# Rotating the queries of the last slots on VectorE, flipping them first, and fewer filler flips at the end

**Profile.** One profiled execution on the slowest core, in us unless ns is written; L12 is line 12 of the kernel. 1 busy time (PEld: TensorE's weight loads), 2 busy tenths in 40 slices (PEclk: granted clock), 3 DMA queues, 4 the chain that ended last, 5 costly groups with the idle time before them and its releaser, 6 DMA issues.

```text
span 328.3 us, 6614 instructions
## 1 busy us (share of the span) xinstructions
PE 310.8 (95%) x1910; PEld 263.2 (80%) x1910; DVE 284.2 (87%) x621; ACT 241.9 (74%) x877; POOL 226.4 (69%) x350
## 2 busy tenths in 40 slices
PE   6998799989998999999999999999999999889986
PEld 5475678878876898889888888889888888777765
DVE  4898798999889998899889998999889988978773
ACT  3897799858685777678787777677887777667631
POOL 5899959888885788487785788488776776344210
PEclk9999999999999999999999999999999999999997
DMA  7901502201000010001000100001000000000000
GB/s 234 329 3 65 175 3 66 65 16 34 1 2 1 26 41 1 2 17 50 0 0 19 46 3 0 0 16 48 0 0 0 33 2 0 2 1 33 2 0 32
DMA packets 7081, 11.23 MB, mean 34 GB/s; under 512 B 912, under 2 KB 5392, under 8 KB 7056
## 3 DMA queue, kind: packets, MB, share of 16 engines
q1 hardware_dynamic: 6480, 9.62, 9.0%
q0 software_dynamic: 288, 1.05, 1.0%
q10 hardware_dynamic: 288, 0.26, 0.2%
HBM read 9.88 MB, written 1.05 MB: 33 GB/s over the span
## 4 chain that ended last, share of the span: by engine, by line
PE 69%; DVE 10%; ACT 8%; POOL 6%; issue 5%; DMA 1%; SPq 0%; DVEq 0%; POOLq 0%; ACTq 0%
PE ps_tr L1143 7%; PE ps_pT L1143 6%; PE ps_o L1138 4%; PE ps_s L1138 4%; PE ps_s L1140 4%; PE ps_s L1139 4%; PE ps_q L1138 3%; PE ps_o L1140 3%; PE ps_o L1139 3%; PE ps_q L1140 3%; PE ps_q L1139 3%; ACT probs L672 3%; PE ps_pT L1139 3%; PE ps_pT L1140 3%; PE ps_pT L1138 3%
## 5 line engine op out<-in xcount | busy, mean ns | idle before, releaser
L672 ACT ACTIVATE probs<-ps_s,sbias,qscale 128x256 f32<-128x256 f32 x124 | 68.7, 562 | 37.9 <-DVE sbias L898 37.1
L763 DVE TENSOR_TENSOR pT_lo<-ps_pT,pT_hi 128x512 fp32r<-128x512 f32 x64 | 43.7, 683 | 7.1 <-ACT pT_hi L545 7.0
L262 POOL TENSOR_TENSOR qrot<-qprod 128x256 f32<-128x256 f32 x30 | 22.1, 738 | 39.5 <-DVE qprod L794 39.1
L545 ACT ACTIVATE pT_hi<-ps_pT 128x512 fp32r<-128x512 f32 x64 | 38.0, 598 | 6.7 <-PE ps_pT L1143 6.7
L1143 PE MATMUL ps_pT<-ident,probs 128*128 128x128 f32 x256 | 38.5, 274 | 3.2 <-DVE probs L927 2.7
L794 DVE TENSOR_TENSOR qprod<-ps_q,q_tab 128x1024 f32<-128x1024 f32 x32 | 39.1, 1221 | 1.7 <-PE ps_q L1140 0.8
L469 POOL TENSOR_TENSOR probs<-probs,rsums_pool 128x512 f32<-128x512 f32 x31 | 32.8, 1059 | 10.3 <-DVE rsums_pool L1095 10.3
L1138 PE MATMUL ps_s<-kT_lo,qT_hi 128*128 128x256 f32 x128 | 38.8, 303 | 0.4 <-DVE qT_lo L763 0.2
L891 DVE TENSOR_REDUCE ps_o<-ps_s 128x2 f32<-128x512 f32 x60 | 38.7, 688 | 0.5 <-PE ps_s L1140 0.5
L1143 PEld LDWEIGHTS ps_pT<-ident,probs 128*128 128x128 f32 x256 | 30.4, 140 | 10.8 <-DVE probs L927 4.0
L1140 PE MATMUL ps_s<-kT_hi,qT_hi 128*128 128x256 f32 x128 | 36.1, 282 | 0.0
(11 more groups left out here) (232 smaller groups left out, 986.2 us busy)
## 6 DMA issues: line engine op xcount, KB each, us to landing
w_raw<-in_weights SPq DMA_DIRECT2D x9, 512.0 KB, 4.9
x_ln<-in_x SPq DMA_DIRECT2D x8, 128.0 KB, 2.0
w_hi<-in_weights POOLq DMA_DIRECT2D x2, 512.0 KB, 6.4
x_res<-in_x SPq DMA_DIRECT2D x8, 128.0 KB, 2.0
out<-later_tokens SPq DMA_DIRECT2D x8, 128.0 KB, 1.9
ctx_raw<-in_ctxT SPq DMA_DIRECT2D x6, 128.0 KB, 2.1
w_raw<-in_weights SPq DMA_DIRECT2D x2, 256.0 KB, 4.5
ffn_in_w<-in_experts_in SPq DMA_DIRECT2D x1, 136.0 KB, 5.7
```

The lines of the kernel that those rows point to most:

```text
L545: return a_.activation(dst, src, ACT.Copy)
L672: ins = a_.activation(probs[:, h, :], ps_s[h // 2][:, (h % 2) * KEYS:(h % 2 + 1) * KEYS], ACT.Exp, bias=sbias[:, h:h + 1], scale=qscale[:, ...
L763: return v_.tensor_tensor(dst, src, hi.bitcast(F32), ALU.subtract)
```

**Timings so far.**

- median of 3 runs: 328.81 us (328.79 to 329.4)
- the profiled execution: 330.07 us, span 328.3 us
- PE busy: 310.8 us, 95%
- DVE busy: 284.2 us, 87%
- ACT busy: 241.9 us, 74%
- POOL busy: 226.4 us, 69%
- share of PE in the chain that ended last: 69%
- waits of PE from 284 to 298 us: DVE probs L927 1.8 us in 2, ACT agT L545 0.2 us in 1
- granted clock 318 to 320, 321 to 324, 325 to 326 us: 1.00, 0.50, 1.00

**Computes.**

```python
q = _rms_norm((draft @ Wq.T).reshape(bsz, draft_len, H, HD), q_norm_w).transpose(0, 2, 1, 3)
k = _rms_norm((kv_in @ Wk.T).reshape(bsz, total_len, KVH, HD), k_norm_w).transpose(0, 2, 1, 3)
q = _rope(q, draft_position_ids)     # x * cos + rotate_half(x) * sin
k = _rope(k, full_position_ids)
scores = jnp.einsum('bhqd,bhkd->bhqk', q, k) * SCALE
probs = jax.nn.softmax(scores, axis=-1)
attn = jnp.einsum('bhqk,bhkd->bhqd', probs, v)
x = x + attn.transpose(0, 2, 1, 3).reshape(bsz, draft_len, H * HD) @ Wo.T
# then: router softmax, top 2 of 8 experts, silu, and their gated sum
x = x + _L0_ffn_ref(_layernorm(x, axis=-1), router_w, down_w, up_w)
```

**Modification.** In slots 28 and 29 (`GROUPS - KV <= n < GROUPS - 2`) GpSimd no longer rotates the queries of the next group. VectorE does it, right behind the two rotary products and ahead of the reciprocals and the scaling of the first two heads' probabilities. In the same slots TensorE flips the queries ahead of the first two heads' probabilities. In the last slot four filler flips stand where twelve stood.

```diff
+        def quick_turn(n):
+            return GROUPS - KV <= n < GROUPS - 2
...
     # GpSimd
-                if n + 1 < GROUPS:
+                if n + 1 < GROUPS and not quick_turn(n):
                     q_add(g + 1)
...
     # VectorE
                     q_products(g + 1, p if s < 3 else 1 - p)
+                if quick_turn(n):
+                    dve.wait_ge(s_qprod, g + 2)
+                    rotate(v_, qrot, qcos, qsin).then_inc(s_qrot, 1)
...
     # TensorE
                 if n == TAIL_TO - 1:
-                    keep_busy(12, ps_s[0])
+                    keep_busy(4, ps_s[0])
...
-                if n < GROUPS:
+                if n < GROUPS and not quick_turn(n):
                     p_flip(g, 0)
...
                     q_flip(g + 1)
+                if quick_turn(n):
+                    p_flip(g, 0)
```

**After the run.** The kernel needs nearly the same time, 0.5% more.

The changed kernel is slower. It took 330.61 us (329.83 to 333.1, 11 runs) against 329.33 us for the kernel before in the same runs (328.51 to 329.54, 11 runs). The ratio is 1.005, with a 95% interval of 1.0033 to 1.0068, which is 1.1 to 2.2 us. The ratio is on record with its interval.

What follows compares the result with a forecast made beforehand. The prediction took TensorE to set the time where the change acts. It summed +0.95 us for slots 28 and 29, -0.9 us at the tail and +0.2 us for the clock to 329.0 us, range 328.3 to 329.9 us.

Steps and rivals of the forecast that it cites:

- Slot 28: Query flip can't start before 287.34 us, when ScalarE has copied agT; both flips run behind it, output products +0.44 us.
- Slot 29: Output products also need aT_lo, which moves by 0.72 us from 296.32 to about 297.05 us: +0.5 us.
- The earlier query flip: Slots 28 and 29: brings nothing, because ScalarE copies qT_hi only behind its squares, at 288.28 and 296.75 us.
- The tail: Kernel's end: with four fillers for twelve, the gated activations' flip starts at 323.2 instead of 324.12 us: about -0.9 us.
- the lower clock: At the end, work brought forward may partly meet 1.2 GHz, giving back 0.1 to 0.4 us; 0.2 in the sum.
- The forecast's own way to a slower kernel: Fewer fillers keep 1.2 GHz to the end; tail saves only 0.4 us, two slots cost 0.5 to 0.6 each: 329.6 us.

Runs made afterwards that it cites:

- second trace: The kernel before, unchanged, run and traced once more: 329.39 us against 329.67, ratio 0.9996 (0.9981 to 1.0011); its recorded execution took 329.86 us.
- first trace: The kernel before, unchanged, as profiled first, the trace the prediction was read from: its recorded execution took 330.07 us.

**Why the prediction was wrong.**

The prediction was 329.0 us, no change, in a range of 328.3 to 329.9 us; the measured time is 330.61 us, 1.28 us over before by the medians. It set two slots that cost 0.95 us against a tail that gives back 0.9 us, 0.2 us of it lost again to the clock.

**The main cause of the measured outcome** is the later restart of TensorE in slots 28 and 29, above all because VectorE's rotation of the queries makes the probabilities and, in slot 29, the low half of the attention (aT_lo) late. From slot 28's query products to slot 30's it took 17.30 us in the kernel before (second trace), 18.45 us in the changed kernel and 18.47 us with the change of the two slots alone. With the rotation alone, in the old order of the flips, it took 18.36 us, 1.06 us more than before; with the new order alone it took 18.01 us, 0.71 us more. The two overlap: in slot 28 either is enough for most of the cost, in slot 29 the rotation sets it (0.76 us alone, against 0.29 us by the order alone). By whole times the rotation alone took 0.35% more than before (0.17 to 0.53%) and so did the change of the two slots with all twelve fillers (0.14 to 0.56%), while four fillers alone moved the time by 0.06% (-0.08 to 0.21%).

**Slot 28: right.** The query flip was to wait for ScalarE's copy of agT, with the probabilities' flip behind it, at +0.44 us. The trace shows the stop of 1.67 us ended by that copy and a slot longer by 0.44 us. The forecast also said that TensorE stopped only ahead of the probabilities' flip; the trace of before has a further stop of 0.16 us, ahead of slot 28's query flip, ended by that same copy. This changes nothing in its sum. With the new order alone the slot grew by 0.42 us, with the rotation alone by 0.30 us: either part is enough to move the output products, by the second flip put behind the late one.

**Slot 29: the right mechanism, mis-sized.** The output products were to wait for the low half of the attention (aT_lo), at +0.5 us. It was 0.72 us. The prediction allowed 0.25 us of slack, from the end of aT_lo at 296.32 us to the output products at 296.57 us in the chain of waits. The timeline has those products start at 296.47 us, and after the change they start 0.15 us behind aT_lo's end (297.98 against 297.83 us). So aT_lo had no slack, and all of the delay that the rotation puts on VectorE came through. With the rotation alone the slot grew by 0.76 us as well. The earlier query flip brought nothing, as forecast: ScalarE's copy of its result (qT_hi) starts 3.60 us behind the query products of slot 29 in the changed kernel (297.50 against 293.90 us) and 3.61 us behind them before.

**The tail: the step that failed.** The flip of the gated activations was said to wait about 0.9 us behind twelve fillers, and this was taken off the median, as if every execution had that wait. It did wait in the one execution that the forecast was read from, where the granted clock was 0.50 (1.2 GHz) from 321 to 324 us and the fillers took 2.77 us. In another execution of the same kernel the clock was 1.00 (2.4 GHz) there, the fillers took 1.47 us and were through before the activations, and the flip started 0.15 us after these. With four fillers alone the kernel took 329.47 us against 329.67, and a gain or a loss of 0.8 us lies outside the interval. So the term was 0.7 us (0.9 less 0.2) and measured nothing that the runs resolve. The forecast even named the lower clock, but only as a loss for the changed kernel, not as the reason why the fillers looked costly before.

How common the low clock is can be estimated from the executions of the kernel before in the experiments. Of 48, 22 had a mean granted clock of 0.994 or 0.995 and a median of 329.86 us; 23 had 0.998 or more and a median of 329.16 us. In the first trace the windows from 320 to 325 us have 0.90, 0.50, 0.50, 0.50 and 0.89 and the one from 327 us has 0.82, so 1.9 us of full clock are lost, 0.6% of the span, which gives its 0.994. That the 22 lost it in the same place wasn't seen in traces. If they did, four fillers should gain in them, and the median with four fillers alone doesn't show it; its 12 executions all had a mean clock of 0.989 to 0.997, so fewer fillers also go with a lower clock. Whether they gain in some executions what they lose in others stays open. The Trainium skill, "TensorE: Matmul & The Clock Gate", Part 1, "What's actually happening", says that the gate's timing runs free of the kernel's start, so that the same kernel can meet it differently from run to run. The two traces of the kernel before agree in that the same stretch has 0.50 in one and 1.00 in the other; the reason for it isn't shown.

**The sum with the measured terms.** 0.44 + 0.72 us and nothing at the tail is 1.16 us, against medians 1.28 us apart and an interval of 1.1 to 2.2 us. The forecast of 329.06 us, rounded to 329.0, missed the 330.61 us by 1.55 us: 0.70 us is the tail, 0.21 us the two slots, 0.52 us the start of the sum (a median of 3 runs, 328.81 us, where 11 runs gave 329.33 us), and 0.12 us is left. Whether four fillers add something of their own in the changed kernel, whose slowest run took 333.1 us, stays open: all its 11 runs had a mean clock of 0.987 to 0.997, and neither the traces nor the intervals resolve a few tenths of a microsecond there. The forecast's own way to a slower kernel, a clock that stays at 1.2 GHz to the end, isn't what the recorded execution shows: its clock was 1.00 until TensorE's last product had ended at 326.06 us.

**What to carry to other kernels.**

Before a gain is read from an engine's stretch near the end, look at the granted clock of that stretch and compare the recorded execution with the median: at 330.07 us against a median of 328.81 us it stood 1.3 us too high, and the gain in it didn't show in the median. An operation moved onto the engine that feeds the bottleneck costs up to its full length where that engine's next results are awaited, even if it frees another engine and its own result comes earlier: the rotation alone, 0.76 us of VectorE's time, cost 0.76 us in slot 29, and 0.30 us in slot 28, where a copy of ScalarE held TensorE back in any case. When two transposes share a stop, run first the one that can start first; the one that waits longer holds back the other (0.42 and 0.29 us here, with the new order alone).

**What the runs showed of the hardware that wasn't expected.**

- The same twelve flips took 2.77 us in one execution and 1.47 us in another, at a granted clock of 0.50 and 1.00, after the same work.
- With four fillers in place of twelve no execution had a mean granted clock above 0.997 (23 executions of two kernels, 0.987 to 0.997); with twelve, 23 of 48 executions of the kernel before had 0.998 or more.
- A low clock isn't a late start: the traces of before started slot 28's query products at 284.36 and 285.14 us, at mean clocks of 0.994 and 1.00. The start of the kernel alone moved by 0.8 us (the first query products started at 12.90 and 13.71 us), so whole times of single executions hide a change of 1 us that marks inside the trace show.
- TensorE restarted 0.15 us after VectorE's end when it waited for act_g (324.42 to 324.57 us) or aT_lo, where in slot 29 of the kernel before the probabilities' flip followed VectorE's end within some 0.05 us (295.40 to 295.45 us).
